# Taking the filling matmuls out of the loop of steps of an attention layer

## The chip, the cores and the metric

One Trainium2 chip, one program on all 8 of its cores. Two cores share a batch element and take turns by tiles of rows. The metric is device time in microseconds of the slowest core; lower is better.

## What is computed

A layer with attention and a feed-forward part, over x of shape (4, 2048, 256). Biases and the rank-16 term are float32 like all else.

```python
x = x + attn(layernorm(x), W_attn, b_attn, W_proj, b_proj)
x = x + ffn(layernorm(x), fast_b, w_fc, w_proj, u, v, gate)

def attn(x, W_attn, b_attn, W_proj, b_proj):          # 16 heads of 16
    q, k, v = split(x @ W_attn + b_attn)
    scores = where(causal, q @ k.T * 0.25, -inf)
    return (softmax(scores) @ v) @ W_proj + b_proj

def bitlinear(x, w):
    scale = clip(mean(abs(w), axis=1), 1e-5)
    return x @ (clip(round(w / scale), -1, 1) * scale).T

def ffn(x, ...):
    h = bitlinear(x, w_fc) + gate * (x @ v.T @ fast_b.T @ u.T)
    return bitlinear(maximum(h, 0) ** 2, w_proj)
```

## The kernel before

The program has three stages: projections of q, k and v (build_qkv), attention (build_attention), and the output projection with the feed-forward part (build_mlp). Each engine's program is a list of instructions in a fixed order, with semaphores between the engines.

Attention works in eight tasks k, numbered from 0. A task is one group of four heads and one chunk of 512 of the core's own rows: tasks 0 to 3 are the four groups on chunk 0, tasks 4 to 7 the same on chunk 1. A task has steps, each one tile of 128 keys against the chunk: 5 steps for a task of chunk 0, 13 for one of chunk 1. A step has four banks, one per head. A half-step is two banks:

- scores (line 1383): PE multiplies keys by queries into a bank of ps_s, of which there are three. The two heads of a half-step stand in the two halves of the array's rows (58 rows each).
- exponentials (1120): ScalarE turns each bank into probs, and signals ring_taken, which frees the bank.
- values (1410): PE multiplies probs by vs into ps_acc, two steps behind; for steps on the diagonal GpSimd has masked probs first.

Softmax needs the row maxima before the scores of a task, so a second stream of items runs ahead of the steps: an item is a max product on PE (form_max, 1362, also in two halves of the rows) into one of two slots of ps_m, and a reduction on VectorE (reduce_max, 1161 and 1168), which frees the slot (slot_freed). A task of chunk 0 has 10 items, one of chunk 1 has 26. Three items behind a task's last, PE transposes its maxima (turn_max, 1346), VectorE copies them to max_rows (1201), and SP stores them as rows of that task's queries (1034). The scores of the task wait for that (rows_in).

The list PLAN sets the order on every engine: first the opening, with the first 28 items (all of tasks 0 and 1 and eight of task 2) and no scores, then the half-steps with some 1.1 items each at first and 1 later. The end of the items is reached well ahead of the end of the steps; behind it the weights of the feed-forward part are formed between the half-steps (form_w1 at 1439 and 1442, form_w2 at 1455).

Keys and queries come from DRAM in stacks (ks, qs, line 708) through SP's queue. For chunk 1 and heads of tasks 4 and 5 the queue holds: stores of rows of tasks 0 and 1, six loads of qs, the stores of rows of task 2, and then twelve loads of ks. The first item of task 4 waits for all of these (stack_in1_0).

A filling matmul (fill, 362) multiplies weights that lie there already into a bank that is overwritten later. Its result is not used. Before the change they stand: 8 at the start of the opening, 2 behind each of its items, 6 more at the end of its tasks and 12 at its end (all into ps_acc); one ahead of each bank's scores in the first five steps (fills_of), 20 in all; four at the end of tasks 2 to 7, behind turn_max and a wait for the next bank (TURN_FILLS), 24 in all; 8 at the start of build_mlp.

Of the kernel before, what the change touches and what calls it, by code (L numbers as in the profile page):

```python
# [31 lines left out]
GH = 4  # L32
# [18 lines left out]
BANKS = 3  # L51
# [68 lines left out]
MAX_END = [i + 1 for i in range(NM) if i + 1 == NM or MAXES[i + 1][0] > MAXES[i][0]]  # L120
# [6 lines left out]
OPENING = MAX_END[1] + 8  # L127
# [66 lines left out]
def plan():  # L194

    by = maxes_by()
    got = [event for y in range(by[0]) for event in max_events(y)]
    for x in range(2 * NS + VALUES_BEHIND + RECIP_OUT + 1):
        s, half = divmod(x, 2)
        if s < NS:  # L200
            items = [event for y in range(by[x], by[x + 1]) for event in max_events(y)]
            got += [("bank", (s, 2 * half)), ("bank", (s, 2 * half + 1))] + items
            if half == 1 and s in DIAGONALS:
                got.append(("mask", s))
        if 0 <= x - VALUES_BEHIND < 2 * NS:
            got.append(("values", (s - VALUES_BEHIND // 2, half)))
        for what, behind in AFTER:
            z = x - VALUES_BEHIND - behind + 1
            if z % 2 == 0 and z // 2 in TASK_END[:-1]:
                got.append((what, TASK_END.index(z // 2)))  # L210
        got += [("other", what) for what, at in AT.items() if at == x]
    return got
# [7 lines left out]
def uses_before(k):  # L220

    return k // 2
# [98 lines left out]

WARM_FILLS, FIRST_FILLS, ITEM_FILLS, LAST_FILLS = 18, 8, 2, 12

ROW_FILLS, TURN_FILLS = 6, 4
FILLED_STEPS = 5

def fills_of(s, bank):  # L330

    return 1 if s < FILLED_STEPS else 0

def load_o(sp, scr, dst_o, dst_r, loaded, c):

    o_dram = scr["o"].rearrange("(k g) (h e) (c s) -> k c (g h) e s", k=KD, e=VW, s=CH)
    r_dram = scr["r"].rearrange("(k g) h (c s) -> k c (g h) s", k=KD, s=CH)
    for k in range(KD):
        sp.dma_start(dst_o[:, k], o_dram[k, c][:, 0:HD]).then_inc(loaded, 16)  # L340
        rows = r_dram[k, c].rearrange("i (x s) -> i x s", x=1)
        sp.dma_start(dst_r[:, k], rows.to_broadcast([KD * GH, HD, CH])).then_inc(loaded, 16)
# [16 lines left out]
def fill(pe, w_o, bank, count):  # L359

    for _ in range(count):
        pe.matmul(bank, w_o[:, 0, 0, 0:P], w_o[:, 0].rearrange("p k d -> p (k d)"), start=True, stop=True, skip_group_check=True)  # L362
# [636 lines left out]
def build_attention(nc, io, keep, scr, sh, lead):  # L999

    with ExitStack() as ctx:  # L1001
# [5 lines left out]
        ps_s, ps_m, ps_acc = lead.ps_s, lead.ps_m, lead.ps_acc  # L1007

        ring_filled, ring_taken = t.sem("ring_filled"), t.sem("ring_taken")
# [9 lines left out]
        PLAN = plan()  # L1019
# [311 lines left out]
        def _(pe):  # L1331
# [8 lines left out]
            def turn_max(k):  # L1340

                pe.wait_ge(max_parted, 2 * (k + 1))
                slot = await_slot(slot_use("rows", k))
                parts = max_parts[k % 2][:].bitcast(F32).rearrange("p r a x -> p (r a x)")
                pe.transpose(ps_m[0:MAX_ROWS, 2 * slot, 0:P], parts, keep["ident"][:]).then_inc(slot_filled, 1)

            def form_max(y):

                k, (kind, pieces) = MAXES[y]  # L1350
                u, c = TASKS[k]
                stacks, slot = sh.stacks(u), await_slot(slot_use("item", y))
                if y in MAX_START:

                    pe.wait_ge(stack_in[stack_for(u, c)], 16 * STACK)
                    if k == TASKS.index((sh.later.units[0], 0)):

                        pe.wait_ge(sh.late_marks, 16 * MARK_LOADS)
                for p, tt, i, k0, col, width in pieces:
                    for r in range(2):  # L1360
                        rows = slice(ROW * r, ROW * r + MARKED)
                        last = pe.matmul(ps_m[:, 2 * slot + r, col:col + width], stacks.q[rows, c, stacks.at(u, p), tt * P:(tt + 1) * P],  # L1362
                                         stacks.k[rows, stacks.at(u, p), i * CH + k0:i * CH + k0 + width], start=True,
                                         stop=True, skip_group_check=True)
                last.then_inc(slot_filled, 1)

            def scores(s, bank):

                k, blocks = STEPS[s]
                u, c = TASKS[k]  # L1370
                stacks, use = sh.stacks(u), GH * s + bank
                if use >= BANKS:

                    pe.wait_ge(ring_taken, use - BANKS + 1)
                if s in TASK_START and bank == 0:

                    pe.wait_ge(rows_in[k % 2], 16 * ROWS * (uses_before(k) + 1))
                if fills_of(s, bank) > 0:
                    fill(pe, keep["w_o"], ps_s[:, use % BANKS], fills_of(s, bank))
                p, r = bank // 2, bank % 2  # L1380
                rows = slice(ROW * r, ROW * r + MARKED + MROWS)
                for j, q0, col, width in blocks:
                    last = pe.matmul(ps_s[:, use % BANKS, col:col + width], stacks.k[rows, stacks.at(u, p), j * P:(j + 1) * P],  # L1383
                                     stacks.q[rows, c, stacks.at(u, p), q0:q0 + width], start=True, stop=True, skip_group_check=True)
                last.then_inc(ring_filled, 1)
# [30 lines left out]
            def turn_low():  # L1416

                pe.wait_ge(slot_freed, len(SLOT_USES))

                pe.wait_ge(late.low_in, 16 * 4)
                for m in range(KH):
                    pe.transpose(ps_m[0:RANK, m // 4, (m % 4) * P:(m % 4 + 1) * P], late.u_in[:, m, :], keep["ident"][:])
                pe.transpose(ps_m[0:RANK, 2, 0:RANK], late.fast[:], keep["ident"][0:RANK, 0:RANK]).then_inc(late.low_turned, 1)

            def low_factor():

                pe.wait_ge(late.low_taken, 1)
                pe.matmul(ps_m[0:RANK, 3, 0:DIM], late.fast_t[:], late.v_in[:], start=True, stop=True).then_inc(late.g_ready, 1)  # L1430
# [27 lines left out]
            def turn_scales():  # L1458

                pe.wait_ge(late.rows_made, 1)

                pe.wait_ge(late.w2_taken, 3)
                for k in range(KD):
                    last = pe.transpose(ps_m[:, 2, k * P:(k + 1) * P], late.scale_rows[:, k], keep["ident"][:])
                last.then_inc(late.s_ready, 1)

            def next_bank(at):

                s, bank = next(x for what, x in PLAN[at:] if what == "bank")  # L1470
                return GH * s + bank

            pe.wait_ge(sh.early_marks, 16 * MARK_LOADS)
            fill(pe, keep["w_o"], ps_acc[:], FIRST_FILLS)
            for at, (what, x) in enumerate(PLAN):
                if what == "bank":
                    scores(*x)
                elif what == "item":
                    form_max(x)
                    if x < OPENING:  # L1480
                        fill(pe, keep["w_o"], ps_acc[:], ITEM_FILLS if x + 1 < OPENING else LAST_FILLS)
                elif what == "rows":
                    if MAX_END[x] < OPENING:
                        fill(pe, keep["w_o"], ps_acc[:], ROW_FILLS)
                    turn_max(x)
                    if MAX_END[x] >= OPENING:
                        bank = next_bank(at)

                        pe.wait_ge(ring_taken, bank - BANKS + 1)
                        fill(pe, keep["w_o"], ps_s[:, bank % BANKS], TURN_FILLS)  # L1490
                elif what == "values":
                    values(*x)
                elif x == "turn_low":
                    turn_low()
                elif x == "low_factor":
                    low_factor()
                elif what == "other" and x[0] == "form_w1":
                    form_w1(x[1])
                elif what == "other" and x[0] == "form_w2":
                    form_w2(x[1])  # L1500
                elif x == "turn_scales":
                    turn_scales()
                elif what == "other" and x[0] == "project":

                    pe.wait_ge(late.w2_taken, x[1] + 1)
                    project(pe, lead, keep["w_o"], 0, x[1])
# [280 lines left out]
```

## Time and profile before

| what | value |
| --- | --- |
| median of the runs | 400.96 us (400.1, 400.96, 401.11) |
| the profiled execution | 400.7 us |
| its span, slowest core (core 2) | 399.0 us |
| spans of the cores | 387.4 to 399.0 us |
| PE, matmuls | 347.4 us busy, 87% |
| VectorE | 298.1 us, 75% |
| ScalarE | 203.8 us, 51% |
| GpSimd | 72.0 us, 18% |

A span runs from a core's first instruction to its last; the execution's own time is some 1.7 us longer. PE is TensorE with its matmuls, DVE is VectorE, ACT is ScalarE, POOL is GpSimd, SP is SyncE, whose queue (SPq) issues most DMAs.
### The profile page before, as it was taken

Reading aid. Unit: us, or ns where it says so; the run is one execution under the profiler, and the core shown is the slowest. Engines: PE = TensorE matmul, PEld = TensorE weight load, DVE = VectorE, ACT = ScalarE, POOL = GpSimd, SP = SyncE. Lnnn points to the kernel's source line nnn. Section 1 sums busy time; section 2 is a strip of 40 time slices with the busy share of each in tenths; the row PEclk is TensorE's granted clock in tenths of the full one; section 3 lists DMA queues with packets and bytes.
Section 4 is the critical chain, followed back from the end, with each engine's and each line's share of the span. In section 5 each row is a group of like instructions: output and inputs, shape, how many; then the busy total and the mean of one; then the engine's idle time right before and its main releaser. Section 6 shows DMA issues by size and latency. Waiting matters only on the chain. (4 is left out here: it accounts for less than half of the span.)

```text
span 399.0 us, 7198 instructions; the slowest of 8 cores (387.4 to 399.0 us)
## 1 busy us (share of the span) xinstructions
PE 347.4 (87%) x2801; PEld 203.0 (51%) x2801; DVE 298.1 (75%) x630; ACT 203.8 (51%) x378; POOL 72.0 (18%) x76
## 2 busy tenths in 40 slices
PE   6059994996599989999999999999999998858995
PEld 2048783453365544545444434444544445648984
DVE  2997981897466478998999899899588765455742
ACT  1014331000004457887987888788885675544370
POOL 5910000000000111111001000100116220172190
PEclk9559997999589999999999999999999999996999
DMA  6559979997150741142220000040048000030101
GB/s 152 129 60 265 164 161 223 177 148 139 33 75 6 106 57 55 29 95 70 58 54 3 2 30 2 24 122 2 3 95 230 21 2 2 28 105 3 53 2 53
DMA packets 23063, 30.30 MB, mean 76 GB/s; under 512 B 6360, under 2 KB 12344, under 8 KB 22868
## 3 DMA queue, kind: packets, MB, share of 16 engines
q1 hardware_dynamic: 21972, 28.78, 34.4%
q10 hardware_dynamic: 1056, 1.05, 1.1%
q8 instruction: 22, 0.36, 0.4%
q14 instruction: 13, 0.11, 0.1%
HBM read 20.01 MB, written 9.62 MB: 74 GB/s over the span
## 5 line engine op out<-in xcount | busy, mean ns | idle before, releaser
L1120 ACT ACTIVATE probs<-ps_s 128x512 f32<-128x512 f32 x288 | 156.8, 596 | 106.9 <-PE ps_s L1383 103.5
L1161 DVE TENSOR_REDUCE maxes<-ps_m 128x2 f32<-128x1024 f32 x80 | 96.8, 1220 | 24.1 <-PE ps_m L1362 23.4
L1410 PE MATMUL ps_acc<-probs,vs 128*32 128x256 f32 (+1 forms) x1280 | 91.5, 368 | 2.3 <-ACT acc_sb L1133 1.9
L1168 DVE CUSTOM_DVE_ANT_0 sums_masked<-ps_m,window 128x512 f32<-128x512 f32 (+1 forms) x128 | 73.4, 620 | 13.2 <-PE ps_m L1362 11.5
L1383 PE MATMUL ps_s<-qs,ks 58*128 58x512 f32 (+3 forms) x384 | 79.5, 413 | 0.0
L1362 PE MATMUL ps_m<-ks,qs 56*128 56x512 f32 (+3 forms) x416 | 68.0, 360 | 9.2 <-issue 7.7
L1092 POOL TENSOR_SCALAR_AFFINE_SELECT probs<-probs 128x512 f32<-128x512 f32 x32 | 21.0, 668 | 275.8 <-ACT probs L1120 275.8
L1383 PEld LDWEIGHTS ps_s<-qs,ks 58*128 58x128 f32 x384 | 36.6, 184 | 54.5 <-ACT probs L1120 41.1
L1362 PEld LDWEIGHTS ps_m<-ks,qs 56*128 56x128 f32 x416 | 38.9, 189 | 22.9 <-issue 12.5
L1410 PEld LDWEIGHTS ps_acc<-probs,vs 128*32 128x32 f32 x1280 | 26.8, 108 | 39.7 <-issue 24.6
L362 PE MATMUL ps_acc<-w_o 128*128 128x512 f32 x86 | 32.0, 487 | 5.7 <-PEq L753 5.7
L1585 POOL TENSOR_TENSOR hid<-square,hid 128x512 fp32r<-128x512 f32 x16 | 24.0, 1522 | 29.1 <-DVE square L1597 23.6
L362 PEld LDWEIGHTS ps_acc<-w_o 128*128 128x128 f32 x86 | 16.5, 220 | 13.5 <-issue 9.6
L362 PE MATMUL ps_s<-w_o 128*128 128x512 f32 x52 | 18.8, 442 | 0.3 <-PEq L1001 0.3
L960 PE MATMUL ps_t<-ident,xn 128*128 128x128 f32 x32 | 5.1, 312 | 15.4 <-DVE xn L508 15.4
L1597 DVE TENSOR_TENSOR square<-relu 128x512 f32<-128x512 f32 x12 | 13.2, 1096 | 5.1 <-ACT relu L1657 4.7
L931 ACT ACTIVATE probs<-ps_qk,b_qk 128x512 fp32r<-128x512 f32 x12 | 8.2, 686 | 10.8 <-PE ps_qk L236 10.8
L1657 ACT ACTIVATE relu<-ps_s 128x512 f32<-128x512 f32 x16 | 9.5, 596 | 7.2 <-PE ps_s L236 5.7
L234 PE MATMUL ps_qk<-xn_t,w_qkv 128*128 128x512 f32 x24 | 10.5, 437 | 2.7 <-DVE xn_t L595 2.7
L234 PE MATMUL ps_s<-mxn_t,w 128*128 128x512 f32 x32 | 12.7, 398 | 0.0
L960 PEld LDWEIGHTS ps_t<-ident,xn 128*128 128x128 f32 x32 | 4.3, 161 | 16.5 <-issue 14.9
L235 PE MATMUL ps_s<-mxn_t,w 128*128 128x512 f32 x32 | 12.6, 395 | 0.0
(139 smaller groups left out, 415.3 us busy)
## 6 DMA issues: line engine op xcount, KB each, us to landing
ks<-k_scr SPq DMA_DIRECT2D x48, 128.0 KB, 6.2
k_scr<-probs SPq DMA_DIRECT2D x8, 512.0 KB, 10.4
qs<-q_scr SPq DMA_DIRECT2D x24, 128.0 KB, 5.0
q_scr<-probs SPq DMA_DIRECT2D x4, 512.0 KB, 4.9
o_scr<-acc_sb SPq DMA_DIRECT2D x8, 256.0 KB, 2.4
ks<-k_marks_scr SPq DMA_DIRECT2D x4, 320.0 KB
x<-in_x SPq DMA_DIRECT2D x2, 512.0 KB, 7.5
x<-in_x ACTq DMA_DIRECT2D x2, 512.0 KB, 5.1
```

Source lines behind the costliest of these rows:

```text
L234: pe.matmul(out, sh, mh, start=start, stop=False)
L235: pe.matmul(out, sh, ml, start=False, stop=False)
L362: pe.matmul(bank, w_o[:, 0, 0, 0:P], w_o[:, 0].rearrange("p k d -> p (k d)"), start=True, stop=True, skip_group_check=True)
L1092: pool.affine_select(out=tile, in_=tile, compare_op=ALU.is_ge, fill=0.0, base=0, pattern=[[0, GH], [1, P]], channel_multiplier=-1).then_in ...
L1120: act.activation(probs[:, s % RING, bank], ps_s[:, k % BANKS], ACT.Exp).then_inc(ring_taken, 1)
L1161: last = dve.tensor_reduce(most[:, :, p, t, spot], ps_m[:, 2 * slot:2 * slot + 2], AX.X, ALU.max)
L1168: last = dve.tensor_tensor_reduce(sums_masked[:, use % SLOTS, r, 0:width], ps_m[:, 2 * slot + r, 0:width], window[:, windowed(t):windowed( ...
L1362: last = pe.matmul(ps_m[:, 2 * slot + r, col:col + width], stacks.q[rows, c, stacks.at(u, p), tt * P:(tt + 1) * P], stacks.k[rows, stacks. ...
L1383: last = pe.matmul(ps_s[:, use % BANKS, col:col + width], stacks.k[rows, stacks.at(u, p), j * P:(j + 1) * P], stacks.q[rows, c, stacks.at( ...
L1410: last = pe.matmul(ps_acc[h * VW:(h + 1) * VW, q0 + a - col:q0 + b - col], vs[:, j, GH * u + h], probs[:, s % RING, h, a:b], start=(s in T ...
L1585: pool.tensor_tensor(hid[:, 1, m], square[:, m], hid[:, 0, m].bitcast(F32), ALU.subtract).then_inc(low_done, 1)
L1597: dve.tensor_tensor(square[:, m], relu[:, m], relu[:, m], ALU.mult).then_inc(dve_squared, 1)
```

## The change

No fill stands inside the loop any more: the functions fills_of and next_bank and the constants TURN_FILLS and FILLED_STEPS go, with the wait for ring_taken ahead of the fills at the ends of tasks. At the end of the opening stand 16 fills in place of 12. On PE that is 44 matmuls less and 4 more; the order on the other engines stays.

```diff
-WARM_FILLS, FIRST_FILLS, ITEM_FILLS, LAST_FILLS = 18, 8, 2, 12
-
-ROW_FILLS, TURN_FILLS = 6, 4
-FILLED_STEPS = 5
-
-
-def fills_of(s, bank):
-
-    return 1 if s < FILLED_STEPS else 0
-
-
+WARM_FILLS, FIRST_FILLS, ITEM_FILLS, LAST_FILLS = 18, 8, 2, 16
+
+ROW_FILLS = 6
...
                     pe.wait_ge(rows_in[k % 2], 16 * ROWS * (uses_before(k) + 1))
-                if fills_of(s, bank) > 0:
-                    fill(pe, keep["w_o"], ps_s[:, use % BANKS], fills_of(s, bank))
                 p, r = bank // 2, bank % 2
...
-            def next_bank(at):
-
-                s, bank = next(x for what, x in PLAN[at:] if what == "bank")
-                return GH * s + bank
-
             pe.wait_ge(sh.early_marks, 16 * MARK_LOADS)
             fill(pe, keep["w_o"], ps_acc[:], FIRST_FILLS)
-            for at, (what, x) in enumerate(PLAN):
+            for what, x in PLAN:
...
                     turn_max(x)
-                    if MAX_END[x] >= OPENING:
-                        bank = next_bank(at)
-
-                        pe.wait_ge(ring_taken, bank - BANKS + 1)
-                        fill(pe, keep["w_o"], ps_s[:, bank % BANKS], TURN_FILLS)
```

On PE, the end of the opening and the first half-step before: ps_s<-w_o are fills, ps_s<-qs,ks scores, ps_m<-ks,qs max products.

```order
L1362 MATMUL ps_m<-ks,qs 128x256 x3
L362 MATMUL ps_acc<-w_o 128x512 x12
L362 MATMUL ps_s<-w_o 128x512 [waits rows_in0]
L1383 MATMUL ps_s<-qs,ks 128x512
L362 MATMUL ps_s<-w_o 128x512
L1383 MATMUL ps_s<-qs,ks 128x512
L1362 MATMUL ps_m<-ks,qs 128x384 [waits slot_freed]
```

The same place after the change, where line numbers are 8 to 10 lower:

```order
L1354 MATMUL ps_m<-ks,qs 128x256 x3
L354 MATMUL ps_acc<-w_o 128x512 x16
L1373 MATMUL ps_s<-qs,ks 128x512 [waits rows_in0]
L1373 MATMUL ps_s<-qs,ks 128x512
L1354 MATMUL ps_m<-ks,qs 128x384 [waits slot_freed]
```

The two fills between the scores are gone, and scores of the two heads stand side by side. On PE, the end of task 4 before (ps_m<-ident,max_parts is the transposition of its maxima, ps_acc<-probs,vs are values):

```order
L1362 MATMUL ps_m<-ks,qs 128x512
L1346 MATMUL ps_m<-ident,max_parts 32x128 [waits slot_freed,max_parted]
L362 MATMUL ps_s<-w_o 128x512 [waits ring_taken]
L362 MATMUL ps_s<-w_o 128x512 x3
L1410 MATMUL ps_acc<-probs,vs 32x256 [waits ring_taken]
```

And after:

```order
L1354 MATMUL ps_m<-ks,qs 128x512
L1338 MATMUL ps_m<-ident,max_parts 32x128 [waits slot_freed,max_parted]
L1400 MATMUL ps_acc<-probs,vs 32x256 [waits ring_taken]
```

Values stand right behind the transposition now.

## Rows read from the trace of the kernel before

**Rows 1.** The page: TensorE's granted clock in 40 equal slices of the span, in tenths.

```profile
PEclk9559997999589999999999999999999999996999
```

**Rows 2.** Windows of core 2: stretch, us, each engine's busy us, clock, DMA share, GB/s.

```profile
120.00:145.00 25.00, 25.00 (x163) 13.67 (x161) 14.45 (x43) 11.96 (x20) 2.36 (x4) 1.00 0.49 66
...
180.00:285.00 105.00, 103.18 (x1099) 46.99 (x1101) 98.56 (x176) 87.27 (x165) 7.50 (x12) 1.00 0.13 35
113.00:358.00 245.00, 234.84 (x2223) 119.28 (x2222) 197.61 (x387) 171.43 (x322) 40.62 (x48) 1.00 0.23 52
```

**Rows 3.** Timeline, end of the opening: start us, us, engine, line, operation, count.

```profile
117.22 3.02 PE L362 MATMUL ps_acc<-w_o 128*128 128x512 f32 x12
```

**Rows 4.** Timeline of PE, one half-step without fills, from scores to scores.

```profile
163.45 0.50 PE L1383 MATMUL ps_s<-qs,ks 58*128 58x512 f32 x2
...
164.13 0.64 PE L1410 MATMUL ps_acc<-probs,vs 128*32 128x256 f32 x8
164.70 0.50 PE L1383 MATMUL ps_s<-qs,ks 58*128 58x512 f32 x2
```

**Rows 5.** Timeline of VectorE, start of the loop; in brackets the idle time before.

```profile
122.03 0.69 DVE L1168 CUSTOM_DVE_ANT_0 sums_masked<-ps_m,window 128x512 f32<-128x512 f32 x1 [3.02 <-PE ps_m L1362]
...
128.27 0.69 DVE L1168 CUSTOM_DVE_ANT_0 sums_masked<-ps_m,window 128x512 f32<-128x512 f32 x1 [0.64 <-PE ps_m L1362]
...
129.50 0.27 DVE L1201 CAST max_rows<-ps_m 32x128 fp32r<-32x128 f32 x1
```

**Rows 6.** SP's queue, landing of the loads of ks, and PE behind them.

```profile
129.80 1.27 SPq L1034 DMA_DIRECT2D qs<-max_rows  x2
131.12 6.16 SPq L708 DMA_DIRECT2D ks<-k_scr  x12
...
DMA to landing us min/median/max: 3.0/6.2/9.1
...
146.08 0.49 PE L1362 MATMUL ps_m<-ks,qs 56*128 56x512 f32 x2 [0.64 <-DMA ks<-k_scr]
...
151.67 0.40 PE L1362 MATMUL ps_m<-ks,qs 56*128 56x512 f32 x2
```

**Rows 7.** PE in the opening, then windows of core 2 around two waits.

```profile
103.75 0.79 PE L1362 MATMUL ps_m<-ks,qs 56*128 56x512 f32 x2 [7.70 <-issue]
...
105.62 0.79 PE L1362 MATMUL ps_m<-ks,qs 56*128 56x512 f32 x2
106.34 1.22 PE L362 MATMUL ps_acc<-w_o 128*128 128x512 f32 x2
...
104.00:108.00 4.00, 4.00 (x12) 1.81 (x12) 2.98 (x8) 0.00 (x0) 0.00 (x0) 0.50 0.02 4
108.25:112.00 3.75, 3.75 (x11) 2.59 (x9) 1.31 (x4) 0.00 (x0) 0.00 (x0) 0.50 0.00 0
113.00:117.00 4.00, 4.00 (x20) 1.92 (x21) 4.00 (x11) 0.00 (x0) 0.00 (x0) 1.00 0.55 100
...
361.00:364.75 3.75, 3.75 (x18) 3.75 (x19) 0.86 (x2) 2.30 (x5) 2.56 (x2) 0.50 0.02 4
365.25:368.00 2.75, 2.75 (x25) 2.75 (x25) 2.04 (x9) 0.00 (x0) 0.00 (x0) 1.00 0.01 3
```

**Rows 8.** Timelines at the ends of tasks 4 and 7, and the first form_w1.

```profile
183.31 0.27 PE L1346 MATMUL ps_m<-ident,max_parts 128*32 128x128 f32 x1 [0.52 <-DVE maxes L1161]
183.34 1.18 PE L362 MATMUL ps_s<-w_o 128*128 128x512 f32 x4
...
185.84 1.23 DVE L1161 TENSOR_REDUCE maxes<-ps_m 128x2 f32<-128x1024 f32 x1 [1.36 <-PE ps_m L1362]
...
285.88 1.19 PE L362 MATMUL ps_s<-w_o 128*128 128x512 f32 x4
...
288.11 2.15 ACT L1120 ACTIVATE probs<-ps_s 128x512 f32<-128x512 f32 x4 [1.02 <-PE ps_s L1383]
...
300.44 1.12 PE L1439 MATMUL ps_m<-u_t,g_mat 16*128 16x512 f32 x2
```

## What was predicted before the change ran

> **What bounds the kernel now.** I read the page first: its row of TensorE's granted clock is at 9 except in three dips, at the start, in the opening and in the last stage [rows 1]. Then one window per stage, on the slowest core. The loop of steps begins at 120. In its first 25 us (ten half-steps, the five filled steps) PE is busy all the time, while VectorE has 14.5 us of work and ScalarE 12.0. From 180 to 285 PE and VectorE are both nearly full (103.2 and 98.6 of 105 us) [rows 2]. So PE sets the pace early, and later VectorE does: a half-step needs 1.25 us of PE (scores and max products 0.34 each, values 0.57, from start to start [rows 4]), but between the fills at the ends of tasks 4 and 7, at 183.34 and 285.88 [rows 8], lie 78 half-steps: 102.5 us, 1.31 each.
>
> **Part 1, four fills more at the end of the opening.** Twelve took 3.02 us [rows 3], 0.25 each: +1.0 us. Nothing covers it: VectorE is idle there for 3.02 us, waiting for the loop's first max products [rows 5].
>
> **Part 2, the twenty fills in the first five steps.** A fill uses all rows of the array and a score half of them, so a fill also hinders the overlap of two scores: by the rows a filled half-step takes 25/10 = 2.5 us, an unfilled one 1.25. Up to 12 us of PE time go. What is late next? First VectorE. The run of twelve ends at 117.22 + 3.02 = 120.24, and its first reduction of the loop starts at 122.03 [rows 3, 5]. Now that follows one pair of scores (0.34) and one max product (about 0.3): 120.24 + 1.0 + 0.64 = 121.9, 0.15 earlier. From there to its copy of task 2's maxima at 129.50 it waited once, 0.64 us [rows 5]. That wait goes, so the copy moves by 0.8 us and no more.
>
> That copy releases SP. The stores of max_rows start at 129.80, and behind them in the same queue stand the twelve loads of ks, from 131.12; the last is issued before 137.3, and one takes up to 9.1 us to land [rows 6]. They feed the item that opens task 4 (the first at the tenth half-step), and PE waited for them until 146.08 [rows 6]. The loads move with the copy: now that item starts at 145.3. PE, without fills, is there much sooner: seven half-steps of about 1.25 us behind 128 give 136.7. So **the time won becomes a wait of some 8.5 us**. Of 12 us, 0.8 remain.
>
> Two ends for what follows, counted at the item of the thirteenth half-step (matmuls at 151.67 before [rows 6]). If PE went on at full clock, VectorE would start at 145.8, and that item needs the slot that its third reduction frees: three of 1.23 us [rows 8] and some 0.3 for the small steps on task 3's maxima, so 149.7, **-2.0 us** (the four fills at task 3's end are in this). But the clock will not be full. In the opening the same core waited 7.7 us, and behind that the clock read 0.50, the lower of the two levels (1.2 GHz), from 104.0 to 112.0 with PE at work, and 1.00 from 113 on [rows 7]: some 8.8 us behind the restart at 103.75. In the last stage, restarted just ahead of 361, it read 0.50 up to 364.75 and 1.00 from 365.25: 4.3 us [rows 7]. A wait of 8.5 us is longer than the opening's 7.7.
>
> Price of the low clock: no row shows the loop at 0.50. A max product with 512 columns took 0.72 us from its start to the next one's there (105.62 to 106.34 [rows 7]), 0.34 at full clock between other neighbours [rows 4], so doubling of everything is the upper bound, 2.5 us per half-step. Estimate: scores and max products each longer by one fill's 0.25, values by two, 1.25 + 1.0 = 2.25 us; lower bound 2.0. Against the 1.31 that VectorE allows, each microsecond at low clock loses 0.4 (0.34 to 0.48 by the bounds). Step by step from 145.3 at 2.25: the thirteenth half-step's item starts at 152.3, +0.6 after 7 us; with 4.3 us at low clock about -0.3; with 8 us, **+1.0**. I take 8 us, near the 8.8 of the opening, whose wait resembles this one most.
>
> The Trainium skill (TensorE: Matmul & The Clock Gate, "HAM oscillation — how this bites in real kernels") says that a wait for DMA between groups of matmuls throttles the array, so that the next group starts cold. By that rule this restart is at low clock, and the trace agrees (0.50 behind both waits); with the gate left open the sum would end 3.0 us lower.
>
> **Part 3, four fills at each task's end.** At task 4's end the four take 1.18 us from 183.34, values and scores follow, and VectorE, which sets the pace here, idles 1.36 us until 185.84 [rows 8]. Without the fills values start some 1.05 earlier, and VectorE's idle shrinks to 0.3. The ends of tasks 4, 5 and 6 are three of this pattern: 3 x 1.03 = **-3.1 us**. At 285.9 no max products are left; ScalarE waits 1.02 us until 288.11 [rows 8], and gets nearly all back: **-1.0**. The wait for ring_taken in front of the fills costs nothing by itself, as the next scores wait for the same. For task 2's end the fills are in part 2. Nothing else is queued on PE between; loads of x, o and w_proj wait for ring_filled or fc_done, and move along. The last stage is as before.
>
> **Sum**: +1.0 (parts 1 and 2 up to the thirteenth half-step, the opening's own +1.0 being inside) - 3.1 - 1.0 = -3.1 us. The profiled execution took 400.7 (its span is 399.0, 1.7 lie around it), so 397.6; the runs' median of 400.96 is 0.3 above that execution, so **397.9 us**.
>
> **Rivals.**
> *A, the clock stays low for long (slower).* Where it came back in the opening, a run of six to eight fills stood in the code; with two fills per max product it read 0.50 from 104.0 to 108.0 [rows 7]. The loop has no such run any more, and nothing dense until the first form_w1 (300.44 before [rows 8]). For it: these rows. Against it: at low clock PE has no gaps in the loop, and values fill it well. It decides from 15.7 us at low clock, the D at which 1.0 + 0.4 x (D - 8) - 4.1 = 0. At D = 30: +5.7, 406.7. To the first form_w1, about 101 half-steps with items at 2.25 - 1.31 = 0.94 more: +95, near 493. Chance 0.29 for D above 18.5, of which 0.05 for the whole loop.
>
> *B, no change.* D between 12.5 and 18.5 gives -1.2 to +1.2 us: 399.8 to 402.2. Chance 0.15. It needs no new mechanism, only that thinner work needs twice the 8 us.
>
> *C, the clock does not fall.* 400.96 - 2.0 - 3.1 - 1.0 = 394.9. For: only that the loads might land sooner than 15 us behind the first of them. Against: two waits of shorter length at 0.50. If the loads had no part at all, the ten half-steps would take some 14 us in place of 25, 390 us; the wait at 146.08 speaks against it. Chance 0.05.
>
> *D, the clock falls at task ends.* PE waits 0.52 us there [rows 8], now with no fills behind. Each fall with 8 us at low clock costs 0.4 x 8 = 3.2 us, and five ends 16: 414. From two falls on it is slower. Against: from 113 to 358 the clock reads 1.00, those waits included [rows 2]. Chance 0.06. The skill's page on the clock gate, section "A second HAM failure mode: psum-queue depth-cycling", says that small idles between groups make the gate swing. By that rule D would be the outcome; no row inside the loop here shows it, but before the change fills stood beside each of those waits.
>
> **How the numbers follow.** Forecast (D up to 12.5 us, 396 to 399.8) 0.45; A 0.29; B 0.15; C 0.05; D 0.06. About 0.3%, 1.2 us, is what a measurement here can tell from no change. Faster: 0.45 + 0.05 = 0.50. Same 0.15. Slower: 0.29 + 0.06 = 0.35. The likeliest case has its own range of 396 to 399.8. For 8 in 10, the low end takes in C's 394.9 and a little; above, B and half of A are needed (D up to about 32 us): 408.
>
> **What would show it.** (1) PE waits for ks ahead of the first item of task 4 some 8 us, not 0.6. (2) That item starts 0.8 us earlier relative to the loop's first fill. (3) The clock reads 0.50 behind it; the time until 1.00 is the term that decides: under 12.5 us faster, over 18.5 slower. (4) Half-steps there at 2.0 to 2.5 us. (5) VectorE's idle behind the copies of maxima of tasks 4, 5 and 6 is 0.3, not 1.36. (6) The last stage, from its first matmul on, is unchanged. The forecast is wrong if (1) is small (then C), or if (3) lasts, or if 0.50 shows up near the task ends.

## The result, and the profile after

The changed kernel takes **397.95 us** (median of 20 runs), the kernel before 401.72 us in its 20 runs beside them. The ratio is 0.992, with a 95% interval of 0.9894 to 0.9946: some 3 us less. Ratios here and below leave out executions that took over 1.5% more than the kernel's fastest, or in which one die ran over 1% longer than the other at a lower clock. The profiled execution took 397.66 us, with a span of 395.9 us on core 3.

The page's row of the granted clock, forty slices of the span, in tenths:

```profile
PEclk9559997899588569999999999999999999997999
```

Against [rows 1] there is a new dip, in slices 13 to 15. Windows of core 3 say where it lies (us, then the busy time of PE, PEld, DVE, ACT and POOL with counts, clock, DMA share, GB/s):

```profile
124.00:129.00 5.00, 3.35 (x26) 1.73 (x22) 4.55 (x14) 4.24 (x8) 0.64 (x1) 1.00 0.00 0
129.10:152.90 23.80, 21.65 (x154) 10.91 (x154) 14.98 (x42) 10.15 (x19) 2.49 (x4) 0.50 0.47 69
153.00:185.00 32.00, 31.42 (x368) 15.86 (x362) 31.18 (x59) 26.66 (x53) 5.68 (x10) 1.00 0.22 56
180.00:285.00 105.00, 103.17 (x1120) 46.65 (x1116) 100.44 (x181) 89.75 (x170) 7.47 (x12) 1.00 0.15 36
153.00:357.00 204.00, 194.18 (x1971) 96.51 (x1965) 172.80 (x318) 156.79 (x297) 36.27 (x43) 1.00 0.19 50
```

Core 3's first scores start at 123.60. From 129.1 to 152.9 the clock is at 0.50, where it was 1.00 throughout [rows 2]. From 153 to the end of the loop it never falls again. On every core the fall comes 3.8 to 5.5 us behind the first scores, and 17 to 24 us of the loop (21.8 in the mean) run at 0.50. On five of the eight these are two stretches, as on core 1, where PE waits for ks from 141.83 to 145.89:

```profile
126.50:139.90 13.40, 12.52 (x83) 6.43 (x85) 8.66 (x27) 5.43 (x10) 1.22 (x2) 0.50 0.54 81
140.10:143.40 3.30, 1.73 (x30) 1.09 (x28) 2.60 (x9) 2.17 (x4) 0.63 (x1) 1.00 1.06 127
143.60:150.20 6.60, 4.31 (x32) 2.03 (x34) 2.89 (x5) 1.37 (x3) 0.59 (x1) 0.50 0.06 7
...
145.89 0.80 PE L1354 MATMUL ps_m<-ks,qs 56*128 56x512 f32 x2 [4.06 <-DMA ks<-k_scr]
```

There the clock comes back 10 to 14 us behind its fall, in the loop's own work, and falls once more during the wait for ks or, on one core, 0.9 us behind it. In core 3's window from 180 to 285 VectorE is now busy for 100.4 of 105 us, 98.6 before.

The timeline of core 3, the start of the loop (start us, us, engine, line, operation, tiles, shapes, count, in brackets the idle time of the engine before it and what ended it):

```profile
119.74 3.93 PE L354 MATMUL ps_acc<-w_o 128*128 128x512 f32 x16
123.60 0.51 PE L1373 MATMUL ps_s<-qs,ks 58*128 58x512 f32 x2
...
124.38 0.69 DVE L1160 CUSTOM_DVE_ANT_0 sums_masked<-ps_m,window 128x512 f32<-128x512 f32 x1 [2.87 <-PE ps_m L1354]
...
125.75 0.50 PE L1354 MATMUL ps_m<-ks,qs 56*128 56x512 f32 x2 [0.38 <-DVE maxes L1160]
...
127.04 0.50 PE L1354 MATMUL ps_m<-ks,qs 56*128 56x512 f32 x2 [0.56 <-DVE maxes L1164]
...
128.17 0.51 PE L1354 MATMUL ps_m<-ks,qs 56*128 56x256 f32 x4 [0.39 <-DVE maxes L1153]
...
130.03 0.37 PE L1338 MATMUL ps_m<-ident,max_parts 128*32 128x128 f32 x1 [1.35 <-DVE maxes L1160]
...
131.02 0.27 DVE L1193 CAST max_rows<-ps_m 32x128 fp32r<-32x128 f32 x1
...
132.63 6.24 SPq L700 DMA_DIRECT2D ks<-k_scr  x12
...
135.38 0.80 PE L1373 MATMUL ps_s<-qs,ks 58*128 58x384 f32 x4
...
137.65 0.80 PE L1373 MATMUL ps_s<-qs,ks 58*128 58x384 f32 x4
...
139.92 0.80 PE L1373 MATMUL ps_s<-qs,ks 58*128 58x256 f32 x4
...
142.09 0.80 PE L1373 MATMUL ps_s<-qs,ks 58*128 58x256 f32 x4
...
146.99 0.79 PE L1354 MATMUL ps_m<-ks,qs 56*128 56x512 f32 x2 [1.19 <-DMA ks<-k_scr]
...
153.54 0.40 PE L1354 MATMUL ps_m<-ks,qs 56*128 56x512 f32 x2
```

Read it from the top. The 16 fills take 3.93 us. In the first four half-steps there are no values yet, and without fills PE runs into VectorE again and again: waits of 0.38, 0.56, 0.39 and 1.35 us, where PE had been busy for 25.0 of 25 us [rows 2]. In the middle of this thin stretch, at 129.1, the clock falls. From there a half-step takes 2.27, 2.27 and 2.17 us (135.38, 137.65, 139.92, 142.09), so PE reaches the first item of task 4 late and waits only 1.19 us for ks, at 146.99. The clock is back at 153.0, 6.0 us behind that restart, in the loop's own work.

The end of task 4 on core 3 answers to [rows 8]:

```profile
185.21 0.27 PE L1338 MATMUL ps_m<-ident,max_parts 128*32 128x128 f32 x1 [0.53 <-DVE maxes L1153]
185.41 0.16 PEld L1400 LDWEIGHTS ps_acc<-probs,vs 128*32 128x32 f32 x8
185.41 0.64 PE L1400 MATMUL ps_acc<-probs,vs 128*32 128x256 f32 x8
...
186.81 1.23 DVE L1153 TENSOR_REDUCE maxes<-ps_m 128x2 f32<-128x1024 f32 x1 [0.43 <-PE ps_m L1354]
```

Values stand 0.20 us behind the transposition, and VectorE idles 0.43 us instead of 1.36. At task 7's end ScalarE's wait of 1.02 us [rows 8] is gone too; six exponentials follow one another:

```profile
284.97 0.28 PE L1338 MATMUL ps_m<-ident,max_parts 128*32 128x128 f32 x1
285.13 3.33 ACT L1112 ACTIVATE probs<-ps_s 128x512 f32<-128x512 f32 x6 [0.18 <-PE ps_s L1373]
```

The opening ahead of the loop differs by several us between cores and executions of one kernel. So the stages are compared on a scale that starts at VectorE's copy of task 1's maxima (L1193, L1201 before), in us from there to the copies of later tasks and to the last values' end, each the mean of the eight cores of one profiled execution:

| kernel | task 2 | task 3 | task 4 | task 7 | last values |
| --- | --- | --- | --- | --- | --- |
| before | 17.1 | 38.3 | 72.0 | 174.0 | 227.0 |
| changed | 16.2 | 38.7 | 71.7 | 170.9 | 223.2 |
| difference | -0.9 | +0.4 | -0.3 | -3.1 | -3.8 |

Up to task 4's copy the change gives next to nothing in sum, with the four added fills inside; nearly all of the gain lies behind it, where only the fills at the ends of tasks have gone. From the last values' end to the end of the span 60.1 us passed in the mean before and 59.0 after, but between 58.5 and 60.0 in the profiled executions of the variants below, which do not touch this part; nothing is concluded from it.

### The profile page after: what moved, and what is told of

It reads as the page before. It is cut to its first block and busy times, and to the rows that moved or that the text cites. A ratio compares the mean times of both kernels' runs of the same rounds, so it can differ in the third digit from the quotient of the medians.

```text
span 395.8 us, 7118 instructions; the slowest of 8 cores (380.9 to 395.9 us)
## 1 busy us (share of the span) xinstructions
PE 338.3 (85%) x2761; PEld 197.4 (50%) x2761; DVE 298.6 (75%) x630; ACT 203.0 (51%) x378; POOL 74.4 (19%) x76
## 5 line engine op out<-in xcount | busy, mean ns | idle before, releaser
L1400 PE MATMUL ps_acc<-probs,vs 128*32 128x256 f32 (+1 forms) x1280 | 94.6, 379 | 2.3 <-ACT acc_sb L1125 1.9
L1354 PE MATMUL ps_m<-ks,qs 56*128 56x512 f32 (+3 forms) x416 | 67.1, 370 | 12.6 <-issue 6.1
L1373 PE MATMUL ps_s<-qs,ks 58*128 58x512 f32 (+3 forms) x384 | 76.8, 425 | 0.0
L1373 PEld LDWEIGHTS ps_s<-qs,ks 58*128 58x128 f32 x384 | 35.8, 192 | 54.9 <-ACT probs L1112 47.8
L354 PE MATMUL ps_acc<-w_o 128*128 128x512 f32 x90 | 32.8, 481 | 6.9 <-PEq L745 6.9
L354 PEld LDWEIGHTS ps_acc<-w_o 128*128 128x128 f32 x90 | 17.3, 219 | 14.7 <-issue 10.8
L500 DVE TENSOR_SCALAR xn<-x,mv_attn,rstd_attn 128x256 f32<-128x256 f32 x16 | 16.1, 1066 | 0.3
L952 PEld LDWEIGHTS ps_t<-ident,xn 128*128 128x128 f32 x32 | 4.3, 162 | 17.1 <-issue 15.5
```

Source lines behind the costliest of these rows:

```text
L500: last = eng.tensor_scalar(xn[:, t], x[:, t], self.mv[:, t, 0:1], self.rstd[:, t:t + 1], ALU.subtract, ALU.mult)
L1400: last = pe.matmul(ps_acc[h * VW:(h + 1) * VW, q0 + a - col:q0 + b - col], vs[:, j, GH * u + h], probs[:, s % RING, h, a:b], start=(s in T ...
```

## The experiments

The theory after the first comparison: the fills at task ends are the gain. (Task 4's copy and the like are places on the scale of the table above, in the profiled execution of each variant.) The first five steps are held by three things that take each other's place, the fills, the low clock and the loads of ks. The rivals: the freed 12 us of PE carry part of the gain; the low clock is the whole of what is lost; the four fills more at the opening's end hold the clock up. Medians and ratios are against the kernel before, run beside each group.

**Only the fills at task ends go.**

```diff
                     turn_max(x)
-                    if MAX_END[x] >= OPENING:
-                        bank = next_bank(at)
-                        pe.wait_ge(ring_taken, bank - BANKS + 1)
-                        fill(pe, keep["w_o"], ps_s[:, bank % BANKS], TURN_FILLS)
```

> Only the four fills at each task's end go; the twenty fills of the first five steps and the 12 at the opening's end stay. My theory: these 24 fills are the whole gain. Between the copies of the maxima of tasks 4, 5, 6 and 7 each interval shrinks by 0.9 us as in the changed kernel, behind task 7's by 0.7, at task 3's end by about 0.7, and at task 2's end by nothing, since PE waits for the loads of ks behind it. Sum 3 x 0.9 + 0.7 + 0.7 = 4.1 us less than the kernel before, so as fast as the changed kernel (3.8 less) or a little faster; the clock stays at 1.00 from the loop's start to its end. Rival: the first five steps give part of the gain; then this is 1 to 2.5 us faster than before and clearly slower than the changed kernel.

Measured: ratio 0.9875 (0.9806 to 0.9945), -5.0 us; the loop is 4.3 us shorter (222.7). Each of the intervals between the copies of tasks 4 to 7 is 0.92 us shorter. Two details missed. At task 2's end the fills were not wholly hidden: on the five cores that kept the clock, task 3's copy comes at 37.5 in place of 38.3. And three cores did not keep it. Windows of core 5:

```profile
116.30:141.30 25.00, 24.14 (x157) 13.09 (x156) 15.75 (x49) 12.79 (x22) 2.50 (x4) 1.00 0.50 65
141.60:151.60 10.00, 9.98 (x65) 4.10 (x69) 5.68 (x10) 4.55 (x10) 0.64 (x1) 0.50 0.01 3
152.00:185.00 33.00, 32.23 (x379) 16.32 (x377) 32.18 (x61) 26.90 (x53) 6.21 (x10) 1.00 0.29 67
```

The clock falls at 141.5, just where PE had waited 1.18 us for ks. This gives the price of the low clock in the loop: with 3.4, 6.8 and 10.2 us at 0.50, cores 0, 4 and 5 reach task 4's copy at 71.7, 72.6 and 74.1, the other five at 70.3 in the mean. That is 0.42, 0.33 and 0.37 us lost per us at 0.50. It is not the wait's length alone that decides: core 1 waited 1.17 us and kept its clock.

**Only the step fills go, with 16 at the opening's end.**

```diff
-WARM_FILLS, FIRST_FILLS, ITEM_FILLS, LAST_FILLS = 18, 8, 2, 12
+WARM_FILLS, FIRST_FILLS, ITEM_FILLS, LAST_FILLS = 18, 8, 2, 16
...
-FILLED_STEPS = 5
+FILLED_STEPS = 0
```

> Only the twenty fills of the first five steps go and 16 fills stand at the opening's end; the fills at the tasks' ends stay. My theory: 12 us of PE work less, but the items of task 4 wait for ks, and the clock falls to 0.50 in these steps as in the changed kernel; the time up to the copy of task 3's maxima is 0.4 us longer than before, so the total is 0 to 0.8 us over the kernel before. Rival: the first five steps carry the gain, and this is 2 us or more faster than before.

Measured: ratio 0.997 (0.9927 to 1.0013), -1.2 us with an interval that holds zero; the loop is 1.1 us shorter, all of it up to task 3's copy (37.3). The sign was expected the other way (0 to 0.8 us longer). PE waited for ks on two cores only, not on all. The clock falls on all eight cores, 3.6 to 5.1 us behind the first scores. The 1.1 us are net of the four added fills, which cost 1.1 us by the next run: so taking the 20 fills out of the five steps, some 12 us of PE's time, gave about 2 us here. Without the fills at task ends it gave less: the next kernel differs from that of the first experiment in these 20 fills alone, and its loop is 0.5 us shorter (222.2 against 222.7). The gains of the parts do not add up, and the rival that gives the step part 2 us or more is not excluded by the total, whose interval reaches 2.9 us.

**Twelve fills at the opening's end, else as changed.**

```diff
-WARM_FILLS, FIRST_FILLS, ITEM_FILLS, LAST_FILLS = 18, 8, 2, 16
+WARM_FILLS, FIRST_FILLS, ITEM_FILLS, LAST_FILLS = 18, 8, 2, 12
```

> The changed kernel with 12 fills at the end of the opening instead of 16. My theory: the four were uncovered, and everything behind them comes 1.0 us earlier: 4.8 us less than the kernel before. The clock falls some 5 us behind the first scores all the same. Rival: the four fills keep the clock up for longer; without them it falls earlier or stays at 0.50 for longer, and the time is that of the changed kernel or above (3.8 us less than before, or not as much).

Measured: ratio 0.9848 (0.9788 to 0.9908), -6.1 us; the loop is 4.8 us shorter than before, 1.1 less than the changed kernel. The clock falls 4.5 to 6.4 us behind the first scores. In this kernel the four are a pure cost.

**The loads of ks ahead of the stores of task 2's maxima.** SP's queue no longer puts them behind VectorE's copy.

```diff
-    **{("load", 6 + i // 6, i % 6): i // 2 for i in range(18)},
+    **{("load", 6 + i // 6, i % 6): i // 9 for i in range(18)},
```

> The changed kernel with the twelve loads of ks ahead of the stores of task 2's maxima in SP's queue, so that they no longer wait for VectorE's copy. My theory: the wait for ks ahead of task 4's first item, 1.2 to 4.9 us by core in the changed kernel (mean 2.8), goes away; PE is the later one there at 0.50 and gets on that much earlier, which VectorE can follow only in part: 1 to 2.5 us less than the changed kernel, so 4.8 to 6.3 less than the kernel before. Rival: VectorE sets the pace of these steps and not the loads; then the wait for ks turns into waits for slots, and the time is that of the changed kernel.

Measured: ratio 0.9854 (0.9800 to 0.9908), -5.9 us; the loop is 6.4 us shorter than before, 2.7 less than the changed kernel. No core waits for ks any more. What remains is the clock, and it differs by core: cores 0 and 3 were at 0.50 for 10.2 us and reach task 4's copy at 65.2; the other six, with 17 to 24 us at 0.50, need 69.4 to 71.9. The loads were one of two limits, then, and the low clock the other.

**One fill ahead of each bank in the first two steps (8 fills).** These are the half-steps in which PE waited for VectorE.

```diff
-ROW_FILLS = 6
+ROW_FILLS, FILLED_STEPS = 6, 2
...
+                if s < FILLED_STEPS:
+                    fill(pe, keep["w_o"], ps_s[:, use % BANKS], 1)
                 p, r = bank // 2, bank % 2
```

> The changed kernel with one fill ahead of each bank's scores in the first two steps (8 fills, in the half-steps that have no values yet). My theory: the fall to 0.50 some 4 to 5 us behind the first scores comes from these thin half-steps, in which PE waits for VectorE; with the fills the clock stays at 1.00 there. PE then reaches task 4's first item at full pace and waits 5 to 8 us for ks, as had been predicted for the changed kernel, and the clock falls behind that wait or goes low later. The loads of ks set the time, so the total is within 1 us of the changed kernel (3 to 4.8 us less than before): what the low clock costs ahead of the wait is nothing. Rival: the low clock itself costs the time, and keeping it up gains 2 us or more against the changed kernel.

Measured: ratio 0.997 (0.9936 to 1.0004), -1.2 us, some 2 us less gain than the changed kernel had, and the loop is 1.6 us longer than there (within 1 us was expected). Windows of core 3, whose first scores start at 126.7:

```profile
126.70:148.50 21.80, 17.05 (x145) 9.20 (x144) 15.91 (x49) 12.39 (x22) 2.50 (x4) 1.00 0.46 65
148.80:162.40 13.60, 10.30 (x69) 4.14 (x69) 5.92 (x9) 4.87 (x10) 0.63 (x1) 0.50 0.12 16
162.60:185.00 22.40, 22.18 (x266) 11.35 (x266) 22.00 (x42) 18.05 (x36) 4.35 (x7) 1.00 0.24 67
```

and its timeline at task 4's first item:

```profile
152.10 0.80 PE L1354 MATMUL ps_m<-ks,qs 56*128 56x512 f32 x2 [7.43 <-DMA ks<-k_scr]
```

This is the picture that had been predicted for the changed kernel: full clock up to the wait, 6.6 to 7.7 us of wait on every core, 0.50 behind it (for 3.5 to 10.3 us, 6.5 in the mean). The clock fell on no core ahead of that wait. So it was the first four half-steps, run without fills, that made it fall in the changed kernel, and holding it up there buys only a longer wait. The loss is the loads again: the eight fills put the copy of task 2's maxima at 18.1 instead of 16.2, the loads queue behind it, and task 4's copy is 1.8 us later (73.5).

**Both: the eight fills and the early loads.**

```diff
-    **{("load", 6 + i // 6, i % 6): i // 2 for i in range(18)},
+    **{("load", 6 + i // 6, i % 6): i // 9 for i in range(18)},
...
-ROW_FILLS = 6
+ROW_FILLS, FILLED_STEPS = 6, 2
...
+                if s < FILLED_STEPS:
+                    fill(pe, keep["w_o"], ps_s[:, use % BANKS], 1)
```

> The two filled steps and the early loads of ks together. My theory: with neither the low clock nor the wait for ks, VectorE sets the pace from the first item of the loop on; from the copy of task 1's maxima to that of task 4's 65 to 66 us pass (72.0 before, 71.7 in the changed kernel, 69.3 with the early loads alone), and the total is 8 to 10.5 us less than before, 2 to 4 less than with the early loads alone. Rival: eight fills cost PE as much as the clock gives back, and the total is that of the early loads alone, 5.5 to 6.5 less than before.

Measured: ratio **0.9708** (0.9655 to 0.9761), -11.8 us; the median of all six executions is 391.99. In the profiled one seven cores kept the clock all through the loop and reached task 4's copy at 64.3 to 64.7 (71.7 in the changed kernel). Core 2 fell to 0.50 nonetheless, 4.9 us behind its first scores, for 20.5 us in all, and needed 73.0. Its windows:

```profile
120.38:125.30 4.92, 4.92 (x23) 2.70 (x22) 3.28 (x10) 2.48 (x5) 0.51 (x1) 1.00 1.09 126
125.40:142.30 16.90, 16.55 (x91) 8.13 (x90) 9.46 (x30) 7.61 (x14) 1.26 (x3) 0.50 0.42 50
```

PE was busy for 4.92 of 4.92 us ahead of this fall; the first 4.92 us of the other seven cores' loops show the same, and those kept their clock. So PE's waits for VectorE are not needed for a fall, and whether in the changed kernel they made it, or how little of the array the half-steps use without fills and values, these runs do not separate. Why core 2 alone fell is open.

**The same with 12 fills at the opening's end.**

```diff
-WARM_FILLS, FIRST_FILLS, ITEM_FILLS, LAST_FILLS = 18, 8, 2, 16
+WARM_FILLS, FIRST_FILLS, ITEM_FILLS, LAST_FILLS = 18, 8, 2, 12
```

> The kernel with two filled steps and early loads, with 12 fills at the opening's end in place of 16. My theory: another 1.0 us less, as the four fills are uncovered in every variant: 9 to 11.5 us less than before. Rival: with the clock at stake the four matter, and the clock falls in some cores: the same time as with 16 or more.

Measured: ratio 0.9663 (0.9592 to 0.9734), -13.6 us, but this rests on the two shortest of eight executions (389.1 and 389.3 us). The other six took 392.7 to 397.0, and the median of all eight is 394.55, 8.1 us below the kernel before. In the profiled execution, one of the two, all eight cores keep the clock and need 63.4 us up to task 4's copy; the loop is 12.1 us shorter than before. No trace of the six was kept. In them the slowest core had a mean clock of 0.900 to 0.930, against 0.939 and 0.944 in the two; that would fit single cores falling in the loop, as core 2 above, but it is not shown. The rival of this run is not excluded.

**The kernel before with the early loads alone.**

```diff
-    **{("load", 6 + i // 6, i % 6): i // 2 for i in range(18)},
+    **{("load", 6 + i // 6, i % 6): i // 9 for i in range(18)},
```

> The kernel before, all fills in place, with the early loads of ks. My theory: in the filled steps PE is busy throughout (25.0 of 25 us) and waited 0.64 us at most for ks, so early loads give 0 to 0.7 us: the loads bind only when the fills are gone. Rival: the loads bind on some cores before, too, and 2 us or more are gained.

Measured: ratio 1.0052 (1.0012 to 1.0092), 2 us slower, where 0 to 0.7 less was expected. That the loads do not bind while the step fills stand holds (nothing is gained). The loss shows in two places: 0.5 us up to task 3's copy (38.8), and on five of eight cores 3.4 us at 0.50 behind the end of task 3, which cost 1.4 us each between the copies of tasks 3 and 4 (35.1 to 35.2 against 33.7). Window of core 4, the stretch of its four fills there:

```profile
153.50:156.80 3.30, 3.30 (x15) 1.66 (x16) 1.09 (x2) 0.00 (x0) 0.00 (x0) 0.51 0.04 10
```

PE had waited 1.59 to 1.61 us for VectorE ahead of it on all eight cores, and as long on three cores of the kernel before, where the clock stayed. Why it fell on these five is open.

**No fills at the opening's end**, with eight in the steps and early loads.

```diff
-WARM_FILLS, FIRST_FILLS, ITEM_FILLS, LAST_FILLS = 18, 8, 2, 12
+WARM_FILLS, FIRST_FILLS, ITEM_FILLS, LAST_FILLS = 18, 8, 2, 0
```

> The kernel with two filled steps and early loads, with no fill at all at the opening's end (12 there in the best kernel so far). My theory: these fills are uncovered one by one (four cost 1.08 us), and the clock in the loop is held by the eight fills of the first two steps, not by the run ahead of the loop: 3.0 us less from the copy of task 1's maxima on, so that task 4's copy comes 60.4 us behind it (63.4 with 12). Rival: the run of fills keeps the clock up across the start of the loop; without it the clock falls there on some cores, each of which loses some 8 us (as core 2 of the kernel with 16 fills did: 73.0 us where the others took 64.5).

Measured: **387.54 us**, ratio **0.9617** (0.9558 to 0.9677), -15.4 us: the best kernel of this study, with all four executions between 387.1 and 388.4. In the profiled one task 4's copy comes at 60.8 on average, and the clock stays at 1.00 in the loop of all eight cores. Windows of core 1:

```profile
119.60:144.60 25.00, 22.98 (x214) 11.96 (x213) 22.86 (x64) 16.67 (x32) 3.13 (x5) 1.00 0.40 77
119.60:180.00 60.40, 57.61 (x625) 29.61 (x624) 57.54 (x128) 46.02 (x88) 9.97 (x16) 1.00 0.33 73
```

In the loop's first 25 us VectorE is now busy for 22.9 us, 14.5 before [rows 2]: from the first item on it sets the pace. Its groups between 119 and 180 on the same core (busy us, mean ns, then idle time before them and its cause):

```profile
L1153 DVE TENSOR_REDUCE maxes<-ps_m 128x2 f32<-128x1024 f32 x25 | 29.9, 1218 | 0.9 <-PE ps_m L1354 0.8
L1160 DVE CUSTOM_DVE_ANT_0 sums_masked<-ps_m,window 128x512 f32<-128x512 f32 (+1 forms) x43 | 24.9, 622 | 1.7 <-PE ps_m L1354 1.3
```

**Only the first step filled (4 fills)**, early loads, 12 fills at the opening's end.

```diff
-ROW_FILLS, FILLED_STEPS = 6, 2
+ROW_FILLS, FILLED_STEPS = 6, 1
```

> The kernel with early loads and 12 fills at the opening's end, with only the first step filled (4 fills) in place of the first two (8). My theory: the clock falls because of the four half-steps without values taken together; with half of them unfilled it falls on most cores, some 3 us later than with no filled step, and those lose 5 to 8 us up to task 4's copy (68 to 71 us behind that of task 1, 63.4 with two filled steps). Rival: four fills hold the clock as well as eight, and with 1 us less for PE the time is the same or up to 1 us shorter.

Measured: ratio 0.9827 (0.9751 to 0.9904), -7.0 us. All eight cores fall, 6.2 to 9.5 us behind the first scores, and task 4's copy comes at 68.9. Four fills move the fall by some 3 us and do not avoid it, where eight did in the trace of the kernel with twelve ahead.

**The four fills at task 2's end kept, else as changed.** The step-only kernel had been 1.4 us quicker to task 3's copy than the changed one, and differs from it in no other fills up to there.

Against the kernel before:

```diff
-WARM_FILLS, FIRST_FILLS, ITEM_FILLS, LAST_FILLS = 18, 8, 2, 12
+WARM_FILLS, FIRST_FILLS, ITEM_FILLS, LAST_FILLS = 18, 8, 2, 16
...
-FILLED_STEPS = 5
+FILLED_STEPS = 0
...
-                    if MAX_END[x] >= OPENING:
+                    if x == 2:
```

> The changed kernel with four fills kept at one place, the end of task 2, in the stretch in which the clock is low and the loads of ks are awaited. My theory, from the kernel without the filled steps but with all fills at task ends (1.0 us less than before up to task 3's copy, where the changed kernel has 0.4 more): these four stand in front of a wait, so they cost nothing, and they bring the clock back before ks lands. So 1.4 us less than the changed kernel up to task 3's copy (1.0 less than before), and some 5 us less than before in all. The clock returns 25 us behind the first scores on most cores (28 to 32 in the changed kernel). Rival: the difference was one of executions; then task 3's copy comes 0.4 us later than before, as in the changed kernel.

Measured: ratio 0.9895 (0.9849 to 0.9941), -4.2 us; task 3's copy at 38.2, 0.5 earlier than in the changed kernel, neither of the two expected values. The clock is back 25 us behind the first scores on one core only, which reaches that copy at 37.0. Whether these four fills are worth anything is not settled.

**The changed kernel once more.**

> The changed kernel once more, beside the run above on the same chip. My theory: its stages repeat: task 3's copy 0.4 us later than before (-0.2 to 1.0), each later end of a task 0.9 us less, the loop 3.8 us shorter, the clock down 4 to 5.5 us behind the first scores on every core. Rival: the place of the fall is a matter of the execution, and some cores keep the clock.

Measured: ratio 0.9866 (0.9806 to 0.9927). Task 3's copy 0.2 later than before, the loop 4.1 us shorter, the clock down 4.2 to 5.4 us behind the first scores on all eight cores. The stages repeat.

## Why the prediction was right, and where it was not

The forecast of 397.9 us met 397.95, and faster was the right sign. That it met so closely is luck: the kernel before took 401.72 us beside it and not 400.96, and the errors of the parts partly cancel. Point by point:

- **Four fills, +1.0.** Right: 3.93 us for 16, and 1.1 us less without four of them.
- **The copy of task 2's maxima moves by -0.8 and the loads with it.** Right: -0.9 for the copy, and -0.7 for task 4's first item, from 33.5 (the mean of the five cores that waited for ks) to 32.7 on the scale of the table. When eight fills moved the copy by +1.9, task 4's copy moved by +1.8; when the loads left the queue behind it, the limit was gone.
- **"The time won becomes a wait of some 8.5 us."** This step failed: the waits were 1.2 to 4.9 us, 2.8 in the mean. PE was put through the seven half-steps at 1.25 us each, at full clock, and the clock was expected to fall only behind the wait for ks. It fell 3.8 to 5.5 us behind the first scores, since the first four half-steps now have neither values nor fills (with eight fills there it did not); on five cores it had come back by then and fell at that wait as well. The prediction had the work for this reading in hand (VectorE late next, a wait of 0.64 us that goes) but counted what VectorE could do and not how thin that left PE's work. The price was small because the lost time came out of the wait: with the clock held, the wait was 7.1 us and nothing was gained.
- **8 us at 0.50 behind the restart, 2.25 us a half-step, 0.4 us lost per us.** The half-step was right (2.27, 2.27, 2.17), the price too (0.33 to 0.42). The duration was over-sized: 3.7 to 8.3 us, mean 5.5. By the prediction's own formula that makes 0.0 of its +1.0 us at the thirteenth half-step's item; measured was -0.3 at task 4's copy.
- **Task ends, -3.1 and -1.0.** Measured -2.8 (0.92 each, as VectorE still idles 0.43 us and not 0.3) and -0.7. At task 7's end ScalarE does win its 1.0 us, and three cores keep 0.93; on the others 0.5 to 0.6 is left at the last exponential.
- **The sum**: -3.1 predicted. Measured in the loop: -0.3 - 2.8 - 0.7 = -3.8. One term came out 1.3 us better than predicted and the others 0.6 worse; the total hides that they stand against each other.

Of the rivals, A (the clock stays low for long) assumed that the loop alone doesn't bring it back. It did, on every core, without any fill. But the low stretches together were 17 to 24 us, longer than A's deciding 15.7; they did little harm because most of them lay ahead of the wait, where time was to spare. B was a result of that same length and did not come about. C had the shorter wait right and the clock wrong. Its side remark, that without the loads' part the kernel would land near 390 us, came true once the clock was held as well (11.8 us below the kernel before). D (falls at the task ends) did not occur: on core 3 the clock reads 1.00 from 153 to 357 with waits of 0.5 us at the ends of tasks 4 to 6, and no core falls there.

The waits of 0.38 to 1.35 us in the first four half-steps, with the clock falling among them, fit what the Trainium skill describes (TensorE: Matmul & The Clock Gate, "A second HAM failure mode: psum-queue depth-cycling"): small idles between groups of matmuls make the gate swing. The fall on core 2 with eight fills and early loads, behind 4.92 us without an idle, does not. The prediction weighed that rule for the task ends only, where single waits of 0.5 us stand in dense work and the trace does not bear it out.

## What to carry to other kernels

Before filling matmuls are taken out, look in each stretch for what PE will wait for without them, and at every such wait for what the clock does; a stretch without its fills is not the old one minus their time. When a large saving moves the end little, look for the queue entry that is released late. Here twelve loads stood behind a store that waited for VectorE, and only with the loads moved ahead and the clock held by eight fills in the thin half-steps did most of the freed time show: task 4's copy at 64.3 to 64.7 on the seven cores that kept the clock, against 71.7. And fills right ahead of a stretch need not hold the clock in it: the sixteen at the opening's end cost 0.25 us each and did not stop the fall, and with the steps' eight in place the kernel without any of them was the fastest, 387.5 us, with its clock held on all eight cores of its trace. How surely eight fills hold it is less clear: the same kernel with twelve or sixteen fills ahead had longer executions too.

## What the runs showed of the hardware

- On core 3 of the changed kernel the clock fell in the first half-steps behind waits of 0.38, 0.56 and 0.39 us, before one of 1.35 us was over. The prediction had expected it to fall only behind a wait of several us.
- On one core it fell behind 4.92 us in which PE was busy without a pause by the profile, in half-steps with fills; seven cores with the same work kept it.
- It came back in the loop's own work, scores, max products and values in turn, within 3.7 to 8.3 us of the restart behind the wait for ks, without any run of full-row matmuls; on five cores it had been back once before that wait, 10 to 14 us behind the first fall. In the opening a restart had been at 0.50 for 8.8 us with such runs in it [rows 7].
- Waits of nearly the same length ended differently on the cores of one execution (1.18 us with a fall, 1.17 without; 1.6 us with a fall on five cores of eight). A single core can fall where seven do not, and it is then the one that ends last: core 2 with the eight fills and early loads had a span of 394.8 us, the next 388.7.
- What a stretch at 0.50 costs depends on who sets the pace there: 0.33 to 0.42 us per us where VectorE does, next to nothing ahead of a wait for DMA, which was 7.1 us long with the clock held and 2.8 us without.
